# Cross-attention with a gated expert layer on one core: the work ahead of the first batch in another order

**Profiler page.** The page is one execution under the profiler, slowest core; times in us unless marked ns, Lnnn a source line. Parts: engine busy times, 40 slices in busy tenths (PEclk is TensorE's granted clock), DMA queues, the critical chain, the costliest instruction groups (busy, mean ns, idle before and its releaser), DMA issues. The chain is left out here.

```text
span 1092.5 us, 17625 instructions
## 1 busy us (share of the span) xinstructions
PE 932.2 (85%) x5148; PEld 661.9 (61%) x5148; DVE 771.5 (71%) x1723; ACT 595.6 (55%) x1627; POOL 418.9 (38%) x275
## 2 busy tenths in 40 slices
PE   0663699999999999999999999656479999999998
PEld 0331555565565566566556556324478989899997
DVE  3732777877777777777778777351878787878785
ACT  0220677867877887787786787553532232323231
POOL 0478663673574475376367447101000000000000
PEclk9866899999999999999999999778689999999999
DMA  8021626436535544643643653358111111111111
GB/s 269 29 59 34 165 78 167 117 98 178 116 102 154 117 124 131 148 121 104 168 117 103 153 117 96 104 186 263 66 39 59 58 58 58 58 58 58 58 38 39
DMA packets 55452, 116.39 MB, mean 107 GB/s; under 512 B 12984, under 2 KB 21432, under 8 KB 55160
## 3 DMA queue, kind: packets, MB, share of 16 engines
q1 hardware_dynamic: 53280, 115.16, 37.8%
q10 hardware_dynamic: 2136, 0.79, 0.4%
HBM read 47.24 MB, written 17.30 MB: 59 GB/s over the span
## 5 line engine op out<-in xcount | busy, mean ns | idle before, releaser
L489 POOL TENSOR_TENSOR vs<-vs,neg_half 128x16 f32<-128x16 f32 x66 | 195.7, 2980 | 201.6 <-DVE vs L966 201.4
L842 ACT ACTIVATE sc<-sc,nm 128x240 f32<-128x240 f32 x512 | 225.7, 456 | 33.6 <-DVE ed L1014 33.5
L1009 DVE TENSOR_REDUCE pm<-sc 128x64 f32<-128x1024 f32 x128 | 156.4, 1222 | 51.8 <-PE sc L668 48.7
L619 PE MATMUL ring<-wq,xT 128*128 128x512 f32 x256 | 122.6, 623 | 37.7 <-ACT xT L809 19.7
L851 ACT ACTIVATE pt<-sc 128x1024 f32<-128x1024 f32 x128 | 124.2, 1024 | 44.2 <-PE sc L689 44.2
L1452 ACT ACTIVATE hb<-hb 128x352 f32<-128x352 f32 x64 | 31.9, 498 | 186.6 <-DVE hb L1508 186.6
L668 PE MATMUL sc<-KS,QS 96*128 96x256 f32 x512 | 100.5, 320 | 34.8 <-ACT sc L842 34.7
L668 PEld LDWEIGHTS sc<-KS,QS 96*128 96x128 f32 x512 | 72.9, 196 | 89.9 <-ACT sc L842 75.1
L721 PE MATMUL ring<-wo,ot 128*128 128x512 f32 x256 | 122.3, 602 | 0.7 <-DVE ot L1070 0.7
L842 ACT ACTIVATION_READ_ACCUMULATOR sc<-sc,nm 128x1 f32 x512 | 116.9, 228 | 0.0
L619 PEld LDWEIGHTS ring<-wq,xT 128*128 128x128 f32 x256 | 48.3, 199 | 90.9 <-issue 52.1
(11 more groups left out here) (146 smaller groups left out, 1908.2 us busy)
## 6 DMA issues: line engine op xcount, KB each, us to landing
QS<-q_hi SPq DMA_DIRECT2D x128, 128.0 KB, 2.3
KS<-k_hi SPq DMA_DIRECT2D x128, 128.0 KB, 2.3
xin<-in_x_dram SPq DMA_DIRECT2D x16, 512.0 KB, 3.5
QS<-q_lo SPq DMA_DIRECT2D x64, 128.0 KB, 2.3
KS<-k_lo SPq DMA_DIRECT2D x64, 128.0 KB, 2.3
xres<-in_x_dram SPq DMA_DIRECT2D x16, 512.0 KB, 3.2
x_scratch<-xres SPq DMA_DIRECT2D x16, 512.0 KB, 3.9
x<-x_scratch SPq DMA_DIRECT2D x16, 512.0 KB, 3.2
```

Source lines behind the costliest of these rows:

```text
L489: pool.tensor_tensor(w, w, neg_half[0:rows, :], ALU.pow).then_inc(rstd, 1)
L619: last = pe.matmul(bank[:, :], xT[:, kc, t * P:(t + 1) * P], wq[:, kc, :], start=(kc == 0), stop=(kc == KC - 1))
L842: last = act.activation(s, s, ACT.Exp, bias=nm[:, t, h:h + 1], accum_out=den[:, t, h:h + 1])
L1009: dve.tensor_reduce(pieces, s.rearrange("p h (c n) -> p h c n", n=DCA), AX_X, ALU.max, negate=True).then_inc(g_max, 1)
```

**Old kernel.**

- time, median of 3: 1090.41 us (1090.04 to 1091.33)
- profiled execution: 1094.59 us, span 1092.5 us
- busy: TensorE, VectorE, ScalarE, GpSimd: 932.2, 771.5, 595.6, 418.9 us
- mean granted TensorE clock: 0.945 of full speed
- HBM read, written: 47.24 MB, 17.30 MB

**Task.**

```python
y_dca, y_main = y[:, -DCA:, :], y[:, :-DCA, :]
kv_dca = (y_dca @ Wkv_dca + bkv_dca).reshape(b, DCA, 2, H, HD)
k_dca, v_dca = _ln(kv_dca[:, :, 0], kn_dca_w, kn_dca_b), kv_dca[:, :, 1]
q = _ln((x @ Wq + bq).reshape(b, s1, H, HD), qn_w, qn_b)
k = _ln((y_main @ Wk + bk).reshape(b, s2, H, HD), kn_w, kn_b)   # per head, split from [k, v]
ctx = _attn(q, k, v) + DCA_WEIGHT * _attn(q, k_dca, v_dca)
return ctx @ Wo + bo
...
h = gelu(einsum('bsd,bkdf->bksf', x, W1[topk_idx]) + b1g)        # top 2 of 6 experts per batch
return einsum('bk,bksd->bsd', topk_vals, einsum('bksf,bkfd->bksd', h, W2g) + b2g)
```

**Patch.**

- The selector rows are written once, into a small tile `select` of 4 x 256, at the start; two transfers spread them over the heads into both KS tiles. Before, GpSimd wrote them into KS in p1.
- The ten small loads of norm weights and biases go from ScalarE's queue to GpSimd's, behind the first row root. ScalarE loads its table at once and makes `affine_q` late in p1.
- x of batch 1 is loaded ahead of the large weights of the extra keys and of the output. The high part of the key and value weights is made in p1, behind the copies of transposed x. `centre` of the first four tensors runs ahead of batch 1's row statistics, of the last three in p1.
- The extra keys: projection in p1 ahead of Q's transposes; normalising, transposing and copying in p2, behind batch 1's key projection. GpSimd makes the low part of Q before, and the roots of p2 after it. The extra values are stored and loaded back between the copies of Q and of the keys.
- wkv_raw now shares its place with QS1, not with KS.

```diff
     scratch = sb("scratch", [P, 2])
+    select = sb("select", [4, TOK])
     xres = sb("xres", [P, T, D])
...
     vs = sb("vs", [P, 6, H])
-    QS = [early["QS0"], sb("QS1", [ST, HP, G, S], F32R)]
     with ExitStack() as short:
         wkv_raw = short.enter_context(nc.sbuf_tensor("wkv_raw", [P, CC, 2 * D], F32))
+    QS = [early["QS0"], sb("QS1", [ST, HP, G, S], F32R)]
     KS = [sb(f"KS{i}", [ST, HP, G, TOK], F32R) for i in range(2)]
...
     BODY = list(HOME)
-    ONCE = {"YT": 0, "DK0": 1, "DV0": 2, "DK1": 3, "DV1": 0, "KD0": 1, "KD1": 2}
+    ONCE = {"YT": 0, "DK0": 1, "DV0": 2, "DK1": 3, "DV1": 0}
+    KEYS_ONCE = {"KD0": 1, "KD1": 0}
     STATS = ("p0", "p1", "p2", "first", "body")
...
+    def ahead_of_q(step, more):
+
+        names = units(step)
+        return names[:names.index("QT0")] + list(more) + names[names.index("QT0"):]
+
     u = Units(4, [
-        ("p1", units("p1") + list(ONCE), -2, 1),
-        ("p2", units("p2"), -1, 1),
+        ("p1", ahead_of_q("p1", ONCE), -2, 1),
+        ("p2", ahead_of_q("p2", KEYS_ONCE), -1, 1),
         ("first", units("first"), 0, 1),
...
         ("last", units("last"), B - 1, 1),
-        ("tail", units("tail"), B, 1)], {**HOME, **ONCE})
+        ("tail", units("tail"), B, 1)], {**HOME, **ONCE, **KEYS_ONCE})
...
             sp.dma_start(dst, src.partition_broadcast(P)).then_inc(b_ld, 16)
+        sp.wait_ge(xh_rdy, T)
+        sp.dma_start(xin[:, :, :], x_t[1]).then_inc(x_ld, 16)
         sp.dma_start(wdca, Wdca.rearrange("(c p) n -> p c n", p=P)).then_inc(wd_ld, 16)
...
         sp.dma_start(bo_b[:, :], bo.partition_broadcast(P)).then_inc(wo_ld, 16)
+        sp.wait_ge(ones, 8)
+        for i in range(2):
+            sp.dma_start(KS[i][BLK:BLK + 4, :, :, :].rearrange("p h g n -> p (h g) n").bitcast(F32),
+                         select[:, :].unsqueeze(1).broadcast_to([4, H, TOK])).then_inc(sel_ld, 16)
...
         def body(step, b, par):
-            if step == "p2":
-                store_vdca()
             if step == "first":
                 for j in range(2):
-                    wait_evac(sp, "p1", f"KD{j}", -2)
-            if step in KEYED:
-                if step in ATTN:
-                    wait(sp, ctx_rdy, b)
+                    wait_evac(sp, "p2", f"KD{j}", -1)
+            if step in KEYED and step in ATTN:
+                wait(sp, ctx_rdy, b)
                 load_vdca(b + 1, 1 - par)
...
                 stack_rows(QS, 1 - par, q_lo, 1, q_in)
+                if step == "p2":
+                    store_vdca()
+                    load_vdca(0, 0)
                 sp.wait_ge(k_hi_rdy, b + 2)
...
                 shift_rows(sp, par, s_hi, 0)
-            if step in STATS:
+            if step in STATS and step != "p0":
                 load_x(b + 4)
...
-        def selectors():
-
-            for i in range(2):
-                for n, (rows, first, end, value) in enumerate((
-                        (4, 0, KEYS, 0.0), (3, 0, KEYS, 1.0), (2, 0, KEYS, 0.0), (1, 0, KEYS, 1.0),
-                        (4, KEYS, TOK, 1.0), (3, KEYS, TOK, 0.0), (2, KEYS, TOK, 1.0), (1, KEYS, TOK, 0.0))):
-                    wait(pool, ones, 8 * i + n)
-                    pool.memset(KS[i][BLK:BLK + rows, :, :, first:end].bitcast(F32), value).then_inc(ones, 1)
+        for n, (rows, first, end, value) in enumerate((
+                (4, 0, KEYS, 0.0), (3, 0, KEYS, 1.0), (2, 0, KEYS, 0.0), (1, 0, KEYS, 1.0),
+                (4, KEYS, TOK, 1.0), (3, KEYS, TOK, 0.0), (2, KEYS, TOK, 1.0), (1, KEYS, TOK, 0.0))):
+            wait(pool, ones, n)
+            pool.memset(select[0:rows, first:end], value).then_inc(ones, 1)
+
+        def small_loads():
+
+            for n, vec in enumerate((qn_w, qn_b, kn_w, kn_b, kd_w, kd_b)):
+                pool.dma_start(affine[:, n:n + 1], vec.unsqueeze(0).unsqueeze(2).broadcast_to([HP, HD, 1]),
+                               allow_slow_non_contiguous=True).then_inc(af_ld, 16)
+            for g in range(G):
+                rows = (bk, bv)[g // 2].rearrange("(g h w) -> g h w", h=HP, w=W)
+                pool.dma_start(bv_p[:, g:g + 1], rows[g % 2, :, HD:W].unsqueeze(2),
+                               allow_slow_non_contiguous=True).then_inc(bv_ld, 16)
...
                 row_root(0)
+                small_loads()
             if step in KEYED:
+                q_low(b + 1)
+                if step == "p2":
+                    for j in range(2):
+                        wait_evac(pool, "p2", f"KD{j}", -1)
                 dca_keys(b + 1)
-                q_low(b + 1)
                 k_low(b + 1)
...
                     root(4 + c, 4 + c, P)
-                pool.wait_ge(rstd, T + NC + ND)
-                selectors()
-                pool.wait_ge(ones, 16)
-                for j in range(2):
-                    wait_evac(pool, "p1", f"KD{j}", -2)
             if step in ATTN:
...
             for j in range(2):
-                bank = begin(pe, "p1", f"KD{j}", -2)
+                bank = begin(pe, "p2", f"KD{j}", -1)
                 pe.wait_ge(norm, T + ND)
...
                                             dk[:, first:first + P], ident[:, :])
-                last.then_inc(full[u.bank("p1", f"KD{j}")], 1)
+                last.then_inc(full[u.bank("p2", f"KD{j}")], 1)
...
                 pe.wait_ge(sh_in, 32 * (b + 1))
-                pe.wait_ge(ones, 16)
+                pe.wait_ge(sel_ld, 32)
             pe.wait_ge(sc_evac[p % 2], 8 * b + 4 + p // 2)
...
                 values(step, b, par, 1)
+            if step == "p1":
+                project_dca()
+            if step == "p2":
+                dca_k_transposes()
+                scores(0, 0, 0)
             if proj:
...
                 values(step, b, par, 3)
-            if step == "p1":
-                project_dca()
-                dca_k_transposes()
             if step == "p2":
                 pe.wait_ge(wo_ld, 32)
-                scores(0, 0, 0)
...
                           ctx[c * BD:(c + 1) * BD, KEYS:KEYS + DCA, :]).then_inc(y_ld, 16)
-        for n, vec in enumerate((qn_w, qn_b, kn_w, kn_b, kd_w, kd_b)):
-            act.dma_start(affine[:, n:n + 1], vec.unsqueeze(0).unsqueeze(2).broadcast_to([HP, HD, 1]),
-                          allow_slow_non_contiguous=True).then_inc(af_ld, 16)
+
+        act.preload_act_table_set(TABLES)
...
                            ).then_inc(taken(step, name), 1)
-
-        for g in range(G):
-            rows = (bk, bv)[g // 2].rearrange("(g h w) -> g h w", h=HP, w=W)
-            act.dma_start(bv_p[:, g:g + 1], rows[g % 2, :, HD:W].unsqueeze(2),
-                          allow_slow_non_contiguous=True).then_inc(bv_ld, 16)
-        act.preload_act_table_set(TABLES)
-        act.wait_ge(const, 5)
-        act.wait_ge(af_ld, 16 * 6)
-        act.activation(affine_q[:, :], affine[:, 0:2], ACT.Copy, scale=SCALE).then_inc(aq_rdy, 1)
-        act.wait_ge(aq_rdy, 1)
...
-            if step == "p0":
-                act.wait_ge(prep, 4)
-                act.activation(wkv_hi[:, :, :], wkv_raw[:, :, :], ACT.Copy).then_inc(wkv_rdy, 1)
-
             def sq_unit(k):
...
                 act.activation(ld[:, :, :], mant[:, :, :].bitcast(F32), ACT.Ln).then_inc(ln_rdy, 1)
+            if step == "p1":
+                act.wait_ge(prep, 4)
+                act.activation(wkv_hi[:, :, :], wkv_raw[:, :, :], ACT.Copy).then_inc(wkv_rdy, 1)
             if proj:
...
                 probabilities(step, b, 1)
+            if step == "p1":
+                copy_out("p1", -2, "YT", ydT, CC * ND * P)
             if proj:
...
                 probabilities(step, b, 7)
+            if step == "p1":
+                for c in range(ND):
+                    square("p1", -2, f"DK{c}", 4 + c, dca_values(c))
+                act.wait_ge(af_ld, 16 * 6)
+                act.activation(affine_q[:, :], affine[:, 0:2], ACT.Copy, scale=SCALE).then_inc(aq_rdy, 1)
+                act.wait_ge(aq_rdy, 1)
+            if step == "p2":
+                for j in range(2):
+                    affine_out("p2", -1, f"KD{j}", kdT[:, 2 * j:2 * j + 2, :], affine[:, 4:6])
             if proj:
...
                 affine_out(step, b, "QT1", qf[:, 2:4, :], affine_q)
-            if step == "p1":
-                copy_out("p1", -2, "YT", ydT, CC * ND * P)
-                for c in range(ND):
-                    square("p1", -2, f"DK{c}", 4 + c, dca_values(c))
-                for j in range(2):
-                    affine_out("p1", -2, f"KD{j}", kdT[:, 2 * j:2 * j + 2, :], affine[:, 4:6])
-
         walk(act, body)
...
                                       ALU.add).then_inc(taken("p1", name), 1)
-            for c in range(ND):
                 sum_squares(4 + c, 4 + c, dca_values(c))
-            for c in range(ND):
-                normalise(4 + c, 4 + c, dca_values(c))
...
                 group_max(b, 4)
-            if keyed:
+            if keyed and attn:
                 k_high(step, b)
...
                 row_stats(0)
-                centre(0)
```

(29 more changed lines are left out.)

**Forecast.** A chain across engines ahead of batch 0's first scores bounds the kernel: 77 us through batch 1's projections, plus 3 and 17.5, give 97.5, 21 earlier; 1090.4 - 21 = 1069. Predicted 1068 us, 8 in 10 between 1059 and 1079.

**After the run.** Faster: a run takes 2.3% less time than it did.

| | before | changed |
|---|---|---|
| time, median (lowest to highest) | 1090.87 us (1090.04 to 1095.32) | 1067.05 us (1066.12 to 1067.38) |
| ratio | 1 | 0.9768, 95% interval 0.9749 to 0.9787 |
| span of the profiled execution | 1092.5 us | 1065.5 us |
| busy: TensorE, VectorE, ScalarE, GpSimd | 932.2, 771.5, 595.6, 418.9 us | 926.1, 765.5, 595.5, 393.8 us |

The kernel is faster by 2.3%. GpSimd is the engine whose busy time fell most, by 25.1 us; TensorE's and VectorE's fell by some 6 us each.

What follows compares the result with a forecast made beforehand.

Steps and rivals of the forecast that it cites:

- The memsets hold GpSimd ahead of the extra keys: Before batch 0's attention: 16 selector memsets, 30.09 us from 70.42, delay the extra keys' copy; VectorE waits 26.68 us.
- Batch 0's Q projection can start near 17 us: At the start: without TensorE's 15.27 us wait for copies of transposed x, it starts near 17 us instead of 32.39.
- The Q transposes run near 48 us: Batch 0, behind 30.6 us from Q projection to last extra projection: transposes near 48 us, batch 1's projections near 50.
- Batch 1's projections take 27 us before the extra keys: TensorE, batch 1: 12.5 us without the waiting and 14 more until the scores, all 27 ahead of the extra keys.
- Some 3 us for the extra keys: Between batch 1's projections and the high part of the keys: some 3 us, an estimate, added to 77.
- From the high part of the keys to the scores 17.5 us: Last stretch before batch 0's first scores: 17.5 us, taken from the profile of the kernel before.
- the 14 us at the end of its 27: Batch 1's projections: the 14 us until the scores, added to 12.5 us without waiting.
- Forecast 97.5 us for the first scores: Batch 0's first score products: 97.5 us, 21 us earlier than 118.49.
- the start of batch 1's projections: TensorE, behind batch 0's Q transposes: near 50 us instead of 74.04.
- a gain of 21 us: Whole kernel: everything behind the first scores moves along, 1090.4 - 21 = 1069 us.
- The rival mechanism: GpSimd's queue: ten small loads at 5.07 us each, batch 1's variance root near 58 us, about 1100 us; slower given 0.03.

**Why the prediction was right, and where its terms were off.**

The main cause of the gain is the removal of 16 selector memsets, 30.09 us on GpSimd ahead of the extra keys. With the small tile and its two transfers in their place, and nothing else of the change, the kernel before went from 1091.97 to 1075.74 us, 16.2 us (95% interval some 11 to 20). With the memsets alone put back, the changed kernel took 1084.49 us, 17.4 more than its 1067.05. All the rest of the change, with the memsets kept, gave 7.5 us (1091.97 to 1084.49). 16.2 and 7.5 make 23.7, and the whole change measured 23.8, so the two parts add up as far as the intervals tell.

- *The memsets hold GpSimd ahead of the extra keys, and with them the high part of the keys and all behind it.* Right. In the kernel before:

```profile
72.36 1.63 ACT L822 ACTIVATE kdT<-ring,affine 128x512 f32<-128x512 f32 x2 [9.69 <-PE ring L589]
...
79.97 1.39 ACT L822 ACTIVATE kf<-ring,affine 128x480 f32<-128x480 f32 x2
...
100.58 0.24 POOL L494 COPY kf<-kdT 128x64 f32<-128x64 f32 x1
...
116.87 1.97 PE L645 MATMUL ring<-ident,q 128*128 128x128 f32 x8 [3.25 <-DVE q L972]
```

The extra keys were transposed by 73.99 us, but GpSimd copied them at 100.58, when its memsets were done. Why 16 of 30 us: without the memsets the high part of the keys waits for ScalarE's transposed keys instead, which ended at 81.4 us here. That is 19.5 us before 100.94. With the selectors changed alone the high part of the keys started 16.0 us earlier, and not 19.5, because x of batch 1 came 5.2 us later in that run (30.50 instead of 25.33 us) and the start with it.
- *Batch 0's Q projection can start near 17 us, because ScalarE no longer issues ten small loads and copies transposed x first.* It started at 13.88. It needs both. With the ten loads back on ScalarE the kernel took 1076.23 us; on the same chip the kernel before with the selectors changed alone took 1075.74, so nothing was left of the rest of the change. With the loads left on GpSimd but the start in its old order (x of batch 1 loaded last, its statistics ahead of the head means of the key and value weights, the split of these weights ahead of the copies of transposed x) it took 1083.91, 16.5 us above 1067.37 on that chip. In that run x of batch 1 came at 33.43 us, 8.1 later than in the kernel before: SyncE issued its load 4.2 us later, behind the selector transfers, and why it then took 3.9 us longer to come is open. Without these 8.1 us some 8 of the 16.5 would still be lost, an estimate.
- *The Q transposes run near 48 us.* Off: 53.85. I shifted the 30.6 us that lay between the first Q product and the last extra projection in the kernel before; it was 40.1 us (13.88 to 54.01). VectorE did not begin Q's first sum before 26.49, busy with the means of weights that were still landing, batch 1's statistics and the low part of the weights, and the extra projections waited 7.23 us for their own weights' means, which had gone behind batch 0's variances.
- *Batch 1's projections take 27 us before the extra keys.* Off: 19.6 (55.38 to 74.98). The second Q projection took 3.70 us, not 6.47, which is 2.8 of the 7.4. The windows below (length, busy time and count by engine, granted TensorE clock, DMA share, GB/s) show the clock with it: in the kernel before the engine had idled 17.72 us and was granted 0.50, which is 1.2 GHz; in the changed kernel it had run on and was granted 1.00, 2.4 GHz. Another 1.9 us went from the part up to this projection (10.6 us, 55.38 to 65.99, not 12.5), which in the kernel before also began at 0.50 (74 to 79 us). The rest is that the 27 us ran on until the scores, over the normalising and the transposes of Q, and the extra keys wait only for the sums of the keys' squares.

```profile
100.00:110.00 10.00, 5.70 (x7) 2.50 (x8) 6.65 (x7) 0.63 (x1) 7.62 (x6) 0.50 0.46 107
```

```profile
60.00:70.00 10.00, 8.60 (x27) 4.19 (x26) 3.33 (x7) 2.51 (x5) 0.85 (x1) 1.00 0.68 175
```

- *Some 3 us for the extra keys.* 4.6 (74.98 to 79.61).
- *From the high part of the keys to the scores 17.5 us.* Off: 10.3 (79.61 to 89.87). The cast took 0.69 us instead of 2.71, and SyncE copied its result at once, where the low part of Q had gone first (103.13 to 105.54 us). Batch 1's Q transposes, which had run just ahead of the scores (116.87 us in the lines above), follow them now. The forecast counted this stretch twice: the 14 us at the end of its 27 lie within these 17.5.

Forecast 97.5 us for the first scores, measured 89.87. The errors were +5.4 for the start of batch 1's projections, -7.4 for their length, +1.6 for the extra keys and -7.2 for the way from the keys to the scores. Of the 28.6 us that the scores gained, 26.1 reached the first maximum, which stands on VectorE behind the statistics of a later batch's x, and these waited 2.46 us for that x; 27.0 reached the end of the span. That the forecast of 1068 us met 1067.05 is luck in part: a gain of 21 us, 6 us too small for the traces, was taken off a median 4.2 us below the traced execution. The mechanism is shown; the closeness owes something to that.

The rival mechanism, that the ten small loads would hold GpSimd for 5 us each, did not come: on its queue they took some 0.7 us each (6.84 to 13.75 us), and its root of batch 1's variance was out at 27.4 us.

Moving the extra keys to another place gave nothing: with them back at the old place, and all else as changed, the kernel took 1063.98 us, 3.1 less. The wait that it fills had been made by the memsets.

**What to carry to other kernels.**

A constant that repeats over the heads is written once into a small tile and spread by a transfer: 1.96 us of GpSimd here instead of 30. What stands behind the transfer in its queue is issued later: x of batch 1 at 19.27 us instead of 15.07 with the start in its old order. An engine that waits long before a step is worth one question: what does the step wait for once that is gone? Here it was other work of another engine, so 30 us of memsets were worth 16. Two things that hold the same start have to go together: here undoing either one lost at least the 7.5 us that the rest of the change had given.

**What the runs showed of the hardware that I had not expected.**

GpSimd's memsets hold VectorE's operations up. In the changed kernel with the memsets back (57.16 to 87.16 us), VectorE:

```profile
65.49 5.47 DVE L1011 TENSOR_SCALAR xh<-xin,mv,rs 128x512 f32<-128x512 f32 x2
70.88 0.67 DVE L978 TENSOR_REDUCE vs<-sq 128x16 f32<-128x512 f32 x1
```

In the changed kernel, without memsets:

```profile
56.10 0.70 DVE L1067 CAST q_hi<-qf 128x1024 fp32r<-128x1024 f32 x1 [0.56 <-ACT qf L841]
...
66.92 0.99 DVE L1009 TENSOR_SCALAR xh<-xin,mv,rs 128x512 f32<-128x512 f32 x2
```

The two row normalisations take 0.99 us there instead of 5.47, and the cast of Q 0.70 instead of 3.26 under the memsets of the kernel before:

```profile
71.00 3.26 DVE L1058 CAST q_hi<-qf 128x1024 fp32r<-128x1024 f32 x1
```

A reduction that stood behind no held operation kept its 0.67 to 0.69. The Trainium skill, SBUF — State Buffer, section "Who interferes with whom", says that VectorE and GpSimd share a pair of ports, that with VectorE in a two-port mode the one who comes second waits for the other's whole instruction, and that casts and tensor_scalar can enter such a mode while on this chip a reduction cannot. The trace agrees, with these numbers. One of the eight long memsets takes about 3.3 us, and the two row normalisations lost 4.5 us together, so each can have waited for the rest of one.

The small loads cost by their queue: ten loads of 128 single elements took ScalarE's queue 22.4 us to issue in the kernel before (2.74 to 25.17), and GpSimd's 6.9 us in the changed one (6.84 to 13.75).

Kernels with the selector memsets varied more: 1087.83 to 1095.61 us for the kernel before over twelve executions, 1079.6 to 1086.59 over ten with the memsets put back in the changed kernel, against 1066.11 to 1068.76 for the changed kernel over eight. Whether the held operations are the reason is open.
